# Attention of a graph network: backward flows by the larger value, and the own exponential added by GpSimd in pieces

**Profile.** How to read it: one execution, slowest core, us unless ns; L and a number is a source line. 1 busy time by engine, 2 the same in 40 slices (tenths; PEclk the granted TensorE clock), 3 DMA queues, 4 the chain that set the end, 5 groups by cost and what they waited for, 6 DMA issues and landing times. The chain is left out here.

```text
span 2937.4 us, 61501 instructions
## 1 busy us (share of the span) xinstructions
PE 2296.5 (78%) x12592; PEld 1697.7 (58%) x12592; DVE 2079.9 (71%) x5251; ACT 1754.3 (60%) x6849; POOL 1693.7 (58%) x1744
## 2 busy tenths in 40 slices
PE   1588888888887666499950699997888868888886
PEld 1266666666665566465530577776666645656564
DVE  6689999999999688689988555553777733334333
ACT  0378888888887466655530376675777734444433
POOL 1256666666664777577720122224666637777776
PEclk9599999999999898799985799999999968888888
DMA  1167777777776676555520377775666632222221
GB/s 34 26 201 239 239 240 239 239 239 240 239 239 226 171 202 191 163 137 144 146 74 0 87 208 205 209 209 165 191 200 203 206 82 71 71 70 72 70 69 52
DMA packets 579217, 463.37 MB, mean 158 GB/s; under 512 B 103985, under 2 KB 469416, under 8 KB 579130
## 3 DMA queue, kind: packets, MB, share of 16 engines
q1 hardware_dynamic: 534792, 374.84, 42.2%
q0 software_dynamic: 43904, 87.26, 11.7%
q10 hardware_dynamic: 462, 0.60, 0.1%
HBM read 233.63 MB, written 231.21 MB: 158 GB/s over the span
## 5 line engine op out<-in xcount | busy, mean ns | idle before, releaser
L961 POOL DMA_INDIRECT dn_XS<-x,dn_ends x196 | 194.9, 994 | 236.6 <-PE dn_bank L1061 146.0
L839 POOL DMA_INDIRECT gi_XS<-tab,gi_src_now x196 | 208.7, 1065 | 104.1 <-issue 58.2
L821 POOL DMA_INDIRECT gc_XS<-tab,gc_src_now x196 | 202.4, 1032 | 101.8 <-PE gc_bank L758 60.4
L961 POOL DMA_INDIRECT dn_XD<-x,dn_ends x196 | 223.2, 1139 | 60.9 <-issue 59.1
L1370 POOL TENSOR_TENSOR gbt_OUT<-gbt_Y,gbt_sp_rstd 128x512 f32<-128x512 f32 x49 | 53.7, 1096 | 332.4 <-DVE gbt_sp_rstd L884 320.9
L2043 POOL DMA_INDIRECT out<-gi_OUT,gi_now x196 | 207.9, 1061 | 59.7 <-issue 56.9
L1040 PE MATMUL dn_bank<-pair_mix,dn_YT 128*128 128x256 f32 x784 | 195.7, 393 | 48.5 <-DVE dn_YT L1142 48.4
L876 ACT ACTIVATE dn_sp_square<-dn_Y 128x128 f32<-128x128 f32 x784 | 230.0, 296 | 1.6 <-DVE dn_Y L1163 1.3
L821 POOL DMA_INDIRECT s_XS<-tab,s_src_now x196 | 192.9, 984 | 56.2 <-issue 43.9
L821 POOL DMA_INDIRECT ga_XS<-tab,ga_src_now x196 | 186.2, 950 | 63.9 <-issue 53.6
L856 DVE TENSOR_TENSOR_SCAN gi_AG<-same,gi_AG,gi_MS 128x512 f32<-128x512 f32 (+1 forms) x48 | 61.7, 1286 | 202.3 <-ACT gi_MS L2140 202.3
(11 more groups left out here) (406 smaller groups left out, 7860.3 us busy)
## 6 DMA issues: line engine op xcount, KB each, us to landing
dn_X<-x SPq DMA_DIRECT2D x98, 256.0 KB
tab<-dn_X1R SPq DMA_DIRECT2D x98, 256.0 KB, 3.4
tab<-dn_H1R SPq DMA_DIRECT2D x98, 256.0 KB, 3.5
tab<-dn_X2R SPq DMA_DIRECT2D x98, 256.0 KB, 3.9
tab<-dn_X3R SPq DMA_DIRECT2D x98, 256.0 KB
x_own<-dn_XD SPq DMA_DIRECT2D x98, 128.0 KB
tab<-dn_HR SPq DMA_DIRECT2D x98, 128.0 KB
s_XD<-tab SPq DMA_DIRECT2D x49, 256.0 KB
```

The costliest lines, as they stand in the source:

```text
L821: pool.indirect_dma_start(self.bufs[b][:, j * T:(j + 1) * T], None, self.table, bass.IndirectOffsetOnAxis(ap=self.now[b][:, j:j + 1], axis ...
L839: pool.indirect_dma_start(self.bufs[b][:, j * T:(j + 1) * T], None, self.table, bass.IndirectOffsetOnAxis(ap=self.now[b][:, j:j + 1], axis ...
L961: pool.indirect_dma_start(buf[b][:, j * T:(j + 1) * T], None, x, bass.IndirectOffsetOnAxis(ap=ends[b][:, j, which:which + 1], axis=0)).the ...
```

**Old kernel.**

- median of three runs: 2940.47 us (2936.65 to 2943.41)
- the profiled execution, its own time: 2939.46 us
- its span in the trace: 2937.4 us
- VectorE busy, whole span: 2079.9 us (71%)
- TensorE busy, whole span: 2296.5 us (78%)
- VectorE busy, from 1530 to 1646 us (scans to the end of the attention stage): 103.02 of 116 us
- TensorE, ScalarE, GpSimd busy there: 21.31, 10.83, 0.00 us
- granted TensorE clock there: 0.51

**Reference program.**

```python
src = concatenate([edge_index[0], self_idx]); dst = concatenate([edge_index[1], self_idx])
h = (x @ W[r]).reshape(N, HEADS, HEAD_DIM)
score = leaky_relu(a_s[src] + a_d[dst], 0.2)
score = where(mask[:, None], score, NEG)          # edges of this relation, and every node's own
smax = segment_max(score, dst, num_segments=N)
ex = exp(score - smax[dst])
denom = segment_sum(ex, dst, num_segments=N)
alpha = ex / denom[dst]
msg = alpha[:, :, None] * h[src]
rel_out = segment_sum(msg, dst, num_segments=N)
```

**Change tried.** The inverted flags `last`, and the two places that multiply by them, go. The backward scans, and their mending across chunks, combine by `max` in place of `add`. The addition of `own`, the node's own exponential, moves from VectorE, where it stood ahead of the second backward scan as one instruction over 3584 elements, to GpSimd, where it stands behind that scan as seven instructions of 512; each reciprocal waits for its piece.

```diff
-        last = sb("at_last", [Q, CH], BF16)
...
+        flowed, with_own = kit.sem("at_flowed"), kit.sem("at_with_own")
...
+            @block.gpsimd
+            def _(pool):
+                pool.wait_ge(act_out, 1)
+                for n in range(M // 4):
+                    at = slice(n * W, (n + 1) * W)
+                    pool.wait_ge(flowed, n + 1)
+                    nc.gpsimd.tensor_tensor(peak[:, at], peak[:, at], own[:, at], ALU.add).then_inc(with_own, 1)
+
             @block.vector
             def _(dve):
                 v, link = nc.vector, chain.on(dve)
-                link(v.tensor_scalar(last[:, :], k.next84[:, :], -1.0, 1.0, ALU.mult, ALU.add))
-
                 sc.scan(dve, link, work, score[:, :], k.same84[:, :], k.prod_f[:, :], k.flow_f, ALU.max, True)
-                link(v.scalar_tensor_tensor(work[:, :], work[:, :], 0.0, last[:, :], ALU.max, ALU.mult))
-                sc.scan(dve, link, peak, work[:, :], k.next84[:, :], k.prod_b[:, :], k.flow_b, ALU.add, False)
+                sc.scan(dve, link, peak, work[:, :], k.next84[:, :], k.prod_b[:, :], k.flow_b, ALU.max, False)
                 v.sem_inc(act_in, 1)
                 v.tensor_tensor(score[:, :], score[:, :], peak[:, :], ALU.subtract).then_inc(act_in, 1)
                 dve.wait_ge(act_out, 2)
 
                 sc.scan(dve, link, work, score[:, :], k.same84[:, :], k.prod_f[:, :], k.flow_f, ALU.add, True)
-                link(v.tensor_tensor(work[:, :], work[:, :], own[:, :], ALU.add))
-                link(v.tensor_tensor(work[:, :], work[:, :], last[:, :], ALU.mult))
-                sc.scan(dve, link, peak, work[:, :], k.next84[:, :], k.prod_b[:, :], k.flow_b, ALU.add, False)
+                sc.scan(dve, link, peak, work[:, :], k.next84[:, :], k.prod_b[:, :], k.flow_b, ALU.max, False)
+                v.sem_inc(flowed, M // 4)
                 for n in range(M // 4):
                     at = slice(n * W, (n + 1) * W)
+                    dve.wait_ge(with_own, n + 1)
                     link(v.reciprocal(peak[:, at], peak[:, at]))
                     v.tensor_tensor(score[:, at], score[:, at], peak[:, at], ALU.mult).then_inc(factors, 1)
```

**Outcome.** New time over old: 0.9958, so close to no change.

| | before | with the change |
|---|---|---|
| median, first comparison | 2934.97 us (6 runs, 2932.55 to 2943.41) | 2924.23 us (6 runs, 2921.72 to 2928.12) |
| the profiled execution, its own time | 2939.46 us | 2923.9 us |
| its span | 2937.4 us | 2922.2 us |
| the attention stage in it: VectorE's first instruction of the scans to the next stage's first load | 110.22 us | 99.12 us |
| the rest of the span | 2827.2 us | 2823.1 us |

The ratio to the kernel before is 0.9958, with a 95% interval from 0.9946 to 0.9971. By the kernel before's new median that is 12.3 us less; the two medians themselves differ by 10.7 us.

A forecast was written before the change was run, and what follows sets the result against it. The prediction took VectorE's serial chain to bound the attention stage: 12.9 us removed less 1.3 us added gives 11.6 us, and 2940.5 - 11.6 = 2928.9 us. It predicted 2929 us, range 2924 to 2936.

The forecast's parts named there:

- the base of the sum: Whole kernel before the change: its time was taken as 2940.5 us, from which the gain was subtracted.
- VectorE runs one linked chain there, so whatever leaves the chain leaves the end.: Attention stage: VectorE's instructions add up, so removed ones shorten the end; net gain 11.6 us.
- nothing overlaps: Attention stage: the next stage's SyncE loads are issued only at 1646.33 us, after the stage is over.
- The removed time, 12.9 us.: Attention stage, VectorE: flags 1.12 us, clamp with mask 3.92, own-exponential add 3.92, second mask 3.92; together 12.9 us.
- The backward scans cost the same with the larger value as with a sum.: Attention stage, two backward scans: larger value in place of a sum leaves scan and carry step costs the same.
- GpSimd's first addition, which nothing hides, with its handovers: Ahead of the first reciprocal: about 1.1 us bare addition plus an estimated 0.2 us for two handovers, 1.3 us added.
- The six other additions hide for nothing.: Attention stage: the next six GpSimd additions hide behind a reciprocal and a product, 3.99 us per piece.
- The rival that each hidden addition would cost VectorE its full 1.1 us.: Attention stage: six hidden additions each cost VectorE 1.1 us; gain about 5 us, 2935.5 us; within 0.2%, chance 0.14.
- So 2940.5 - 11.6 = 2928.9 us.: Whole kernel: time before, 2940.5 us, less the attention stage's gain of 11.6 us gives 2928.9 us.
- Later stages run otherwise because they start earlier.: 1290 us behind attention: lower clock or worse transfer pairing loses 1.5%, 19 us, about 2948 us; slower, chance 0.03.

**Why the prediction sized the change well and its time badly.**

The step that failed is the base of the sum, 2940.5 us for the kernel before; the runs put it at 2935 to 2937 us. The gain that was subtracted from it, 11.6 us, was close to the 11.1 us of the stage.

The main cause of the measured gain is the shorter serial chain. In the attention stage one VectorE chain runs alone, and four of its instructions went: 1.12 us for the inverted flags and three times 3.92 us for the two masks and the addition, 12.88 us together; 1.78 us came back. The stage went from 110.22 to 99.12 us. With four such instructions put back as work whose result nobody reads, and the change otherwise whole, the kernel took 2938.87 us beside 2936.98, 1.0007 of the time before (0.9996 to 1.0017).

- **"VectorE runs one linked chain there, so whatever leaves the chain leaves the end."** Right. Removing the flags and masks alone shortened the stage by 8.93 us, moving the addition alone by 2.17 us, and the two add up to the 11.10 us of both. That "nothing overlaps" there was said too strongly: in the last part TensorE and ScalarE work on each finished piece while VectorE takes the next reciprocal. But VectorE set the pace: in the trace of the kernel before TensorE waited 2.1 us for each piece, and ScalarE 3.5 us. By the ratios the time fell by 12.3 us in the first comparison (0.9958, 0.9946 to 0.9971) and by 10.6 us in a second (0.9964, 0.9952 to 0.9977); the medians differ by 10.7 and 8.3 us. Both intervals hold 11.1 us (they reach from 8.5 to 15.8 and from 6.7 to 14.1 us), and neither is narrow enough to confirm it by itself.
- **The removed time, 12.9 us.** Right: 12.88.
- **The backward scans cost the same with the larger value as with a sum.** Right: 7.62 us, and 3.95 us for the carry step.
- **GpSimd's first addition, which nothing hides, with its handovers: 1.3 us, from a GpSimd product of 128x512 at 1096 ns.** Mis-sized: VectorE was idle for 1.50 us. The addition took 1.26 us (median of seven, 1259 ns), and two handovers made up the rest, 0.21 us from VectorE to GpSimd and 0.03 us back. Another operation on the same engine gave a price 0.16 us too low.
- **The six other additions hide for nothing.** Almost: two products took 0.80 and 0.82 us in place of 0.69, and the reciprocals behind them came 0.25 us later in all. With this, the mis-sized first addition and a few hundredths elsewhere the forecast gain of 11.6 us became 11.1 us in the stage.
- **The rival that each hidden addition would cost VectorE its full 1.1 us.** Wrong in size, and right that the two engines hold each other up. In these traces only VectorE's two-input product is held up, not the one-input reciprocal, and only for about what is left of the GpSimd instruction that it meets: with one long GpSimd addition in place of the last six, one product took 3.75 us in place of 0.69. In the changed kernel GpSimd was through 9.04 us after it began, so two of seven products met it, each with about a quarter of a microsecond to go.
- **"So 2940.5 - 11.6 = 2928.9 us."** This is the step that failed, by its first term. The 2940.5 was a median of three runs, and the three lay high: three more brought 2932.55 to 2933.28 us, and with more runs the kernel before had medians of 2934.97 (6 runs), 2936.98 (27) and 2934.6 us (15). The kernel with the change took 2924.23 and 2926.26 us, 3 to 5 us under the forecast, the first of them at the very edge of its range. That it still fell inside is luck. With the base at 2934.97 us the same gain gives 2923.4 us, within 1 us of the 2924.23 measured beside it. Against that base, a time of 2929 us would have been a gain of only 6 us, about half of the true one. Why the first three runs were the slowest of the six stays open; the kernel before varied from 2929.49 to 2944.47 us over 27 runs.
- **Later stages run otherwise because they start earlier.** A loss of 19 us there was the strongest way to a slower kernel. It was not seen. The span outside the stage was 2827.2 us before, and 2823.1 and 2827.4 us in two profiles of the changed kernel.

The Trainium skill bears on the held products. Its page "SBUF — State Buffer", section "Who interferes with whom", states that a VectorE instruction with two SBUF inputs contends with a GpSimd instruction that reads SBUF, and that one with at most one SBUF input, outside the modes in which VectorE uses two ports, does not. The same page of the Trainium skill, section "SBUF: two separate sides", states that whichever of the two starts first keeps the shared pair of ports for its whole instruction. This case's traces agree on all three: the product met by one long GpSimd addition took 3.75 us in place of 0.69, the one-input reciprocal beside it stayed at 3.35, and one GpSimd addition of the changed kernel took 1712 ns in place of 1259. The runs show the turns, not the ports: none of them moved an input out of SBUF, and the reciprocal is the only one-input instruction that met GpSimd.

**What to carry to other kernels.**

In a stage where one engine works alone, add up the instructions that leave its chain, from start to start, and check the sum by the stage's own length in the trace: the stage gave 11.10 us, and 11.13 in a second profile, where six whole runs of each kernel could not tell 11 us from 15 and ten beside fifteen just could. A forecast of a small gain is a difference; put it on a base of many runs, or state it as a difference, since the median of three runs of this kernel was 3.5 to 6 us above those of 6, 15 and 27. When work moves to GpSimd beside VectorE, count which two-input VectorE instructions will fall due while it works and how far each GpSimd instruction will then have got; short pieces bound that wait. Seven additions of 512 elements cost the products 0.25 us here, one of 512 and one of 3072 cost them 3.06 us.

**What the runs showed of the hardware.**

- A VectorE product of 84x512 with both inputs in SBUF waited for the GpSimd addition that it met. With about 0.24 and 0.26 us of the addition to go (the whole change), 1.02 us (GpSimd's additions doubled) and 3.20 us (one long addition) it was 0.11, 0.13, 0.87 and 3.06 us late: what was left, less about 0.14 us. The wait lies inside the product's record, which so looks long. A reciprocal of 84x512 took 3.33 to 3.35 us in all of them.
- It holds the other way round: a GpSimd addition that began while such a product was running took 1.48 us in place of 1.03 us, or 1.71 in place of 1.26 us.
- GpSimd's own addition of 84x512 in float32 took 1.26 us with two different inputs (6.65 us for 84x3072) and 1.03 us with the same input twice; its 128x512 product in another stage took 1.10 us.
